# Neighbourhood, self and causal attention: values projected first, key stacks sent during the queries' projection

### What does this kernel compute?

```python
def na_attention(qkv_na, rpb):            # 8 heads of 32, window 7 x 7
    attn = jnp.einsum('bhijd,bhijkld->bhijkl', q * scale, kn) + bias[None]
    a = jax.nn.softmax(attn.reshape(B, HEADS, H, W, KS * KS), axis=-1)
    out = jnp.einsum('bhijkl,bhijkld->bhijd', a.reshape(...), vn)

def self_attention(qkv_self):             # 8 heads of 32, all 2304 positions
    a = jax.nn.softmax(jnp.einsum('bhnd,bhmd->bhnm', q * scale, k), axis=-1)
    out = jnp.einsum('bhnm,bhmd->bhnd', a, v)

# layer 0
qkv = _gn(x) @ W_qkv + b_qkv
x = x + jnp.concatenate([x_na, x_self], axis=-1) @ W_proj + b_proj
# layer 1: 8 heads of 64
q, k, v = _gn(x) @ Wq, _gn(x) @ Wk, _gn(x) @ Wv
att = q @ k.T / sqrt(64) + bias_t + bias_p          # masked, causal in T = 48
x = x + (softmax(att) @ v) @ Wo
```

### What does the change do?

The 12 steps of keys and queries now run all keys first, then all queries, in all three kinds of projection. In the neighbourhood projection the values come before them. SyncE sends values, bands and the keys' stacks as soon as each is there. Of the queries' stacks it sends the first before the barrier and the second behind it. In the causal projection the keys' stacks go out once the keys are split.

```diff
+QK = [(m, c) for m in (1, 0) for c in range(NCH)]      # m: 1 keys, 0 queries
 # SyncE
             def proj(kind, b, g):
                 gi = group_index(kind, b, g)
+                if kind == "na":
+                    hold(sp, s_pe, (gi + 1) * NV)
+                    sp.dma_start(v_d..., Pb...).then_inc(s_vs, 16)
+                    hold(sp, s_vs, (b * G0 + g + 1) * 16)
+                    for cw in range(CW):
+                        for r in range(BR):
+                            sp.dma_start(Vb[r * BW:(r + 1) * BW, cw * NB:(cw + 1) * NB, :], src)\
+                                .then_inc(s_vb, 16)
+                    hold(sp, s_lo, gi * (2 * NCH) + NCH)
+                    for j in range(2):
+                        stack_keys(j, g * H0 + j)
+                elif kind == "causal":
+                    hold(sp, s_lo, gi * (2 * NCH) + NCH)
+                    for j in range(H1):
+                        stack_keys1(j)
                 hold(sp, s_lo, (gi + 1) * (2 * NCH))
                 if kind == "self":
                     queries(0)
...
                 elif kind == "causal":
-                    for j in range(H1):          # KH, KL, QH, QH of head j
-                        ...
+                    stack_queries1(0)
                 else:
-                    for j in range(2):
-                        stack(j, g * H0 + j)
-                    hold(sp, s_pe, (gi + 1) * NV)
-                    ...                          # v_d, wait, 12 loads of Vb
+                    stack_queries(0)
+            def stack_keys1(j):
+                for i, src in enumerate((KH, KL)):
+                    sp.dma_start(KST[D1 * i:D1 * i + D1, j, :], src[D1 * j:D1 * j + D1, :])
+            def stack_queries1(j):
+                for i in range(2):
+                    sp.dma_start(QS[D1 * i:D1 * i + D1, j, :], QH[D1 * j:D1 * j + D1, :])
+            def stack_keys(j, h):
+                for i, k in enumerate((KH, KL, KH, KL)):
+                    sp.dma_start(KST[D0 * i:D0 * i + D0, slot, :], k[r, :])
+                sp.dma_start(TT[:, j % 2], tt_d[h])
+            def stack_queries(j):
+                for i, q in enumerate((QH, QH, QL, QL)):
+                    sp.dma_start(QS[D0 * i:D0 * i + D0, slot, :], q[r, :])
             def na(b, g):
+                stack_queries(1)
                 weights(g + 1)
                 for j in range(2, H0):
...
-                    stack(j, g * H0 + j)
+                    stack_keys(j, g * H0 + j)
+                    stack_queries(j)
             def causal(b, g):
+                stack_queries1(1)
                 weights(g + (2 * G0 + 1))
 # TensorE (ScalarE and VectorE in the same order)
             def proj(kind, b, g):
-                for c in range(NCH):
-                    for m in (1, 0):
-                        n = 2 * c + (1 - m)
+                if kind == "na":
+                    values(kind, gi)
+                for n, (m, c) in enumerate(QK):
                     ...
+                if kind != "na":
+                    values(kind, gi)
```

More of the change, by code:

```diff
@@ L581, in proj @@
                 gi = group_index(kind, b, g)
+                if kind == "na":
+                    hold(sp, s_pe, (gi + 1) * NV)
+                    sp.dma_start(v_d.rearrange("(t p) n -> p t n", p=P),
+                                 Pb[:, 0:T].rearrange("p (t n) -> p t n", n=P)).then_inc(s_vs, 16)
+                    hold(sp, s_vs, (b * G0 + g + 1) * 16)
+                    for cw in range(CW):
+                        for r in range(BR):
+                            src = bass.AP(v_d.tensor, (r * HW + COL0[cw]) * P,
+                                          [[P, BW], [BR * HW * P, NB], [1, P]])
+                            sp.dma_start(Vb[r * BW:(r + 1) * BW, cw * NB:(cw + 1) * NB, :], src)\
[7 more added lines that the diff above has]
+                        stack_keys1(j)
                 hold(sp, s_lo, (gi + 1) * (2 * NCH))
@@ L591, in proj @@
                 elif kind == "causal":
-                    for j in range(H1):
[L593 to L599, removed]
-                else:
-                    for j in range(2):
-                        stack(j, g * H0 + j)
-                    hold(sp, s_pe, (gi + 1) * NV)
[L605 to L613, removed]
@@ L615, in stack @@
-            def stack(j, h):
+                    stack_queries1(0)
+                else:
+                    stack_queries(0)
+            def stack_keys1(j):
+                for i, src in enumerate((KH, KL)):
+                    sp.dma_start(KST[D1 * i:D1 * i + D1, j, :].bitcast(F32),
+                                 src[D1 * j:D1 * j + D1, :].bitcast(F32)).then_inc(s_stk[j], 16)
+            def stack_queries1(j):
+                for i in range(2):
+                    sp.dma_start(QS[D1 * i:D1 * i + D1, j, :].bitcast(F32),
+                                 QH[D1 * j:D1 * j + D1, :].bitcast(F32)).then_inc(s_stk[j], 16)
@@ L617, in stack @@
+            def stack_keys(j, h):
                 r, slot = slice(D0 * j, D0 * j + D0), j % 2
-                for i, (q, k) in enumerate(((QH, KH), (QH, KL), (QL, KH), (QL, KL))):
+                for i, k in enumerate((KH, KL, KH, KL)):
                     sp.dma_start(KST[D0 * i:D0 * i + D0, slot, :].bitcast(F32), k[r, :].bitcast(F32))\
-                        .then_inc(s_stk[slot], 16)
-                    sp.dma_start(QS[D0 * i:D0 * i + D0, slot, :].bitcast(F32), q[r, :].bitcast(F32))\
@@ L624, in stack @@
                     "o p (r c) -> p (o r) c", c=28)).then_inc(n_tt[j % 2], 16)
+            def stack_queries(j):
+                r, slot = slice(D0 * j, D0 * j + D0), j % 2
+                for i, q in enumerate((QH, QH, QL, QL)):
+                    sp.dma_start(QS[D0 * i:D0 * i + D0, slot, :].bitcast(F32), q[r, :].bitcast(F32))\
+                        .then_inc(s_stk[slot], 16)
             def keys(j):
@@ L748, in proj, with values @@
                 pe.wait_ge(s_w, gi * 16 + 16)
-                for c in range(NCH):
-                    for m in (1, 0):
-                        n = 2 * c + (1 - m)
[L752 to L760, removed]
+                if kind == "na":
+                    values(kind, gi)
+                for n, (m, c) in enumerate(QK):
+                    if (m, c) == (0, 0):
+                        pe.wait_ge(s_ws, gi + 1)
+                    if n >= 3:
+                        pe.wait_ge(s_lo, gi * (2 * NCH) + (n - 2))
+                    for k in range(KC):
+                        last = mm(SC[:, (n % 3) * 512:(n % 3) * 512 + CH], Wg[:, k, m * P:(m + 1) * P],
+                                  XN[:, k, c * CH:(c + 1) * CH], start=(k == 0), stop=(k == KC - 1))
+                    last.then_inc(s_pq, 1)
+                if kind != "na":
+                    values(kind, gi)
+            def values(kind, gi):
                 v0 = gi * NV
@@ L1017, in proj @@
                 gi = group_index(kind, b, g)
-                for n in range(2 * NCH):
-                    c, m = n // 2, 1 - n % 2
+                if kind == "na":
+                    values(kind, gi)
+                for n, (m, c) in enumerate(QK):
                     act.wait_ge(s_pq, gi * (2 * NCH) + (n + 1))
```

### Where does the old version spend its time?

The page is one execution under the profiler, slowest core; times in us unless marked ns, Lnnn a source line. Parts: engine busy times, 40 slices in busy tenths (PEclk is TensorE's granted clock), DMA queues, the critical chain, the costliest instruction groups (busy, mean ns, idle before and its releaser), DMA issues.

```text
span 5295.4 us, 82752 instructions
## 1 busy us (share of the span) xinstructions
PE 4691.5 (89%) x27056; PEld 3431.8 (65%) x27056; DVE 2321.1 (44%) x5902; ACT 2200.7 (42%) x3958; POOL 339.4 (6%) x364
## 2 busy tenths in 40 slices
PE   3779899799989999999967789998998799999998
PEld 2668444444458787878747665545444587878786
DVE  3434566266434343434235346644663443434342
ACT  1445344244415353535316434442444153535352
POOL 0323000000000000000004220000000000000000
PEclk8889899899999999999988889998999899999999
DMA  3432100100030101010143420001000301010102
GB/s 125 107 70 49 33 10 8 40 10 10 12 94 20 27 17 30 14 33 11 31 147 82 92 54 8 10 5 43 10 10 22 101 1 43 1 43 1 43 1 72
DMA packets 87810, 203.62 MB, mean 38 GB/s; under 512 B 13640, under 2 KB 60616, under 8 KB 76112
## 3 DMA queue, kind: packets, MB, share of 16 engines
q1 hardware_dynamic: 87376, 198.20, 14.9%
HBM read 59.44 MB, written 34.91 MB: 18 GB/s over the span
## 4 chain that ended last, share of the span: by engine, by line
PE 76%; SPq 7%; DVE 7%; issue 6%; ACT 2%; DMA 1%; DVEq 1%; POOL 0%; ACTq 0%; POOLq 0%
PE SC L712 35%; PE OV L712 27%; PE TP L931 6%; DVE cmax L1334 4%; PE TP L712 3%; PE TP L811 2%; SPq L598 1%; SPq L638 1%; SPq L595 1%; SPq L629 1%; SPq L621 1%; SPq L619 1%; PE TP L857 1%; PE TP L960 1%; DMA v_d<-Pb 1%
## 5 line engine op out<-in xcount | busy, mean ns | idle before, releaser
L712 PE MATMUL OV<-VC,PT 128*128 128x129 f32 (+2 forms) x5856 | 826.5, 279 | 6.3 <-DVE YT L1370 3.9
L712 PEld LDWEIGHTS OV<-VC,PT 128*128 128x128 f32 (+2 forms) x5856 | 739.5, 190 | 61.4 <-DVE YT L1370 24.9
L712 PE MATMUL SC<-KST,QS 128*128 128x512 f32 (+10 forms) x1396 | 615.6, 444 | 184.6 <-SPq L431 122.2
L1356 DVE TENSOR_REDUCE cmax<-SC 128x1 f32<-128x512 f32 (+7 forms) x848 | 497.5, 593 | 636.6 <-PE SC L712 631.6
L1082 ACT ACTIVATE Pb<-SC 128x768 f32<-128x768 f32 x520 | 417.0, 811 | 627.9 <-PE SC L712 319.0
L1098 ACT ACTIVATE Pb<-SC,nmax 128x512 f32<-128x512 f32 (+7 forms) x848 | 505.7, 609 | 325.3 <-PE TP L931 244.8
L1334 DVE TENSOR_REDUCE cmax<-TP 128x1 f32<-128x512 f32 (+1 forms) x940 | 562.9, 624 | 139.3 <-PE TP L712 135.2
L1105 ACT ACTIVATE PT<-TP 128x512 f32<-128x512 f32 (+2 forms) x848 | 455.5, 539 | 404.9 <-PE OV L712 373.9
L712 PE MATMUL SC<-XN,Wg 128*128 128x384 f32 x1536 | 526.2, 506 | 72.3 <-issue 38.6
L712 PEld LDWEIGHTS SC<-XN,Wg 128*128 128x128 f32 x1536 | 303.7, 199 | 287.7 <-issue 99.2
L931 PE MATMUL TP<-ident,Pb 128*128 128x128 f32 (+2 forms) x2928 | 456.5, 276 | 20.6 <-ACT PT L1105 18.6
(11 more groups left out here) (134 smaller groups left out, 5733.1 us busy)
## 6 DMA issues: line engine op xcount, KB each, us to landing
res<-res_d SPq DMA_DIRECT2D x96, 192.0 KB, 2.3
QS<-QH SPq DMA_DIRECT2D x32, 576.0 KB, 10.4
KST<-KH SPq DMA_DIRECT2D x48, 288.0 KB, 5.5
Wg<-in_wgrp SPq DMA_DIRECT2D x17, 768.0 KB, 7.3
KST<-KL SPq DMA_DIRECT2D x40, 288.0 KB, 5.4
YT<-in_x SPq DMA_DIRECT2D x6, 1536.0 KB, 10.7
res_d<-XN SPq DMA_DIRECT2D x6, 1536.0 KB, 5.7
QS<-QH SPq DMA_DIRECT2D x32, 288.0 KB, 5.5
```

What stands on the lines that cost most here:

```text
L712: return nc.tensor.matmul(*args, skip_group_check=True, **kw)
L1356: nc.vector.tensor_reduce(cmax[:, m + c:m + c + 1], SC[:, o:o + L1_CHUNKS[n % NT][c][1]], AX.X, ALU.max).then_inc(c_cm, 1)
```

### What were the times without the change?

| | before |
|---|---|
| median of 3 runs | 5297.09 us |
| profiled execution: time, span | 5297.2 us, 5295.4 us |
| mean granted TensorE clock | 0.949 of full speed |
| TensorE busy | 4691.5 us (89%) |
| VectorE busy | 2321.1 us (44%) |
| ScalarE busy | 2200.7 us (42%) |
| GpSimd busy | 339.4 us (6%) |
| chain that ended last: PE, SPq, DVE, issue | 76%, 7%, 7%, 6% |

### What was predicted before the run?

TensorE carries 89% of the span but idles 122.2 us in 12 gaps waiting for SyncE at the projections' ends. Savings of 48 us (neighbourhood) and 16 us (causal) sum to 64 us, giving 5231 us, range 5208 to 5258.

### What happened to the run time?

New time over old: 0.9819, so faster.

The changed kernel takes 5200.06 us (median of 4 runs, 5198.04 to 5204.64) against 5296.50 us of the kernel before in the same comparison: ratio 0.9819, interval 0.9802 to 0.9836, 96 us less.

The account below looks back on a forecast made before the run.

Parts of the forecast that it names:

- The main cause: End of each projection: TensorE waits 122.2 us in 12 gaps for SyncE to reach the barrier.
- TensorE's own end: Neighbourhood projection: queries and keys take 31.22 us, values 16.24; the order of products does not move the end at 344.8.
- the neighbourhood gap: Ahead of the neighbourhood scores: they start near 356 instead of 368.39, about 12 us earlier, 48 us in four groups.
- the tables' head start: Neighbourhood stage: the bias tables, which start at the barrier, get a head start; no size given.
- the causal gaps: Ahead of the causal scores: gap of 3.34 us, six issues leave it, 2 us less each, 16 in eight groups.
- may spare a few slow matmuls: Behind the gaps: shorter gaps may spare a few slow matmuls; no size, outside the 64 us sum.
- A rival: Causal gap without transfers: slow matmuls come from transfers in flight; clock stays at 1.0, only the gap's growth is added.
- The way to a slower kernel: Query stack queues behind bands and keys, issues at 2.6 us: 4 us late four times, 5313 us; chance of slower 0.02.

### Why was the prediction right in its mechanism and short in its sum?

**The main cause held.** Before the change TensorE finished a projection and then stood idle until SyncE had sent the stacks (queries and keys as the scores read them) and, in a neighbourhood group, had stored the values, waited for them and sent the bands (the values read back): 23.6 to 24.7 us in a neighbourhood group, 3.15 to 3.34 us in a causal one. The change moves most of these issues under the products. In the profiled executions the four neighbourhood groups take 67.4 us less and the eight causal groups 32.3 us less. With the neighbourhood part alone put back the kernel took 5267.19 us instead of 5200.06 us, with the causal part alone put back 5234.13 us: 67 and 34 us. By the ratios to the kernel before, which was some 6 us slower beside these two runs, they are 63 and 29 us. Either way the two make up the gain of 96 us within the few us by which runs scatter. Within the neighbourhood part, putting only the values back behind queries and keys cost 38 us. The 29 us that remain belong to the stacks: the keys' stacks that leave the end of the projection, and the second query stack that now goes behind the barrier; no run parts these two.

**Right: TensorE's own end does not move.** The forecast had queries, keys and values take the same 47.3 us in either order. They take 47.3 us in both traces of the second group.

**Mis-sized: the neighbourhood gap, 12 us less forecast, 14.1 us less measured in the second group and 14.7 us on average.** The forecast placed behind the last product a split (1.5 us), four query transfers (5 us) and a landing (5.5 us), 12 us in all. The gap measured 9.46 us (23.59 before): 1.6 us to the first issue, 3.65 us of issues, and scores 4.2 us behind the last issue's end. The landing itself was as read, 5.53 us, but a landing is counted from the start of its issue; adding it behind the end of all issues counted the last issue twice. The issues also took 0.9 us each and not the 1.3 us assumed, which was the mean over a run of 18: the first two, behind 4.3 us without an issue, went out in 1.15 us together.

**Left at no price: the tables' head start, about 2.2 us per group.** The forecast saw that GpSimd's bias tables, which VectorE adds to the scores, start at the barrier and so ahead of the scores, and put no number to it. In the kernel before, tables and scores began together; VectorE waited 1.45 us for a table at its second addition, and TensorE waited 1.34 and 1.08 us for the softmax of the first pieces. After the change the tables begin 3.36 us ahead of the scores, and TensorE waits once, 0.86 us. When the tables of the changed kernel were made to start with the scores, TensorE waited 1.80 and 1.08 us, and the groups took 2.6 us longer on average, 0.5 us of it because the tables began a little later than they had before the change. Of the 2.2 us, 1.6 are TensorE's shorter waits (2.42 us before, 0.86 after). The rest goes with the granted clock: over the ten microseconds from the first score it averaged 0.50 before the change and in the run with late tables, against 0.64 in the changed kernel. That kernel took 5212.02 us, but the runs scatter enough that only the trace makes this case.

**Left at no price, and the largest miss: the clock behind the causal gaps. 2 us less per group forecast, 4.0 us less measured.** The gap shrank as forecast, by 2.1 us on average. The forecast said only that shorter gaps "may spare a few slow matmuls", outside the sum. They were nearly as dear as the gap: 15.5 us in the eight groups, against 16.8 us for the gaps. Behind the first group's gap of 3.34 us TensorE's granted clock averaged 0.66 of full speed over 9.4 us, that is, the lower of its two levels (1.2 and 2.4 GHz) for some two thirds of them; behind the 1.15 us left it stayed at 1.00, and the first 18 products took 2.78 us instead of 4.96. A rival was that the transfers in the gap slowed the products. It fell: when SyncE was kept from the barrier without a transfer in flight, the gap was 3.56 us with a DMA share of 0.00, the clock over the ten microseconds behind it was 0.71, the first 18 products took 4.96 or 4.97 us in all eight groups, and the kernel took 5236.12 us. Of the 38.7 us that this added to the causal groups, 19.3 were the gaps and 19.4 the slow products, 2.4 us a group. The clue stood in the trace before: one of its eight causal groups shows 2.78 us for the same 18 products, with the clock at 1.00 behind a gap of 3.18 us that was full of transfers (DMA share 1.01). From those products to the next stage that group took 207.2 us, like a group after the change, while the first one took 210.3 us. Why this one group kept its clock is not shown.

The Trainium skill, "TensorE: Matmul & The Clock Gate", section "Why this matters for your kernels", advises against idle gaps between bursts of matmuls because the array falls back to half clock. The traces here agree in all but that one group, with 2.4 us lost per gap in the causal stage when SyncE was kept idle.

**The way to a slower kernel did not come.** It needed the query stack to queue behind bands and keys, so that scores would begin later than before. The ten key and table transfers were issued from 314.68 to about 326.1 (1.1 us each, where this way needed 2.6), the last product ended near 328.8, and the query stack landed within 5.5 us of its issue.

**Sum, corrected.** Neighbourhood, four groups: 58.6 us of gaps and 8.8 us behind them make 67.4, where the forecast had 48 and nothing. Causal, eight groups: 16.8 us of gaps, 13.9 us in the first 18 products and 1.6 us elsewhere in the groups make 32.3, where the forecast had 16. The slow products come to less than eight times 2.4 us because one group before had kept its clock and two had lost less (4.23 and 4.34 us for the first 18 products).

### What carries over to other kernels?

Price an idle gap of TensorE by its length and by what the granted clock does behind it: here a gap of 3.3 to 3.6 us mostly cost some 2 us more in slow products, one of 1.15 us cost nothing more. Count a landing from the issue's start, and ask which other engine starts at the same barrier, since a wait left over on one engine can hide that engine's start. Before reordering products, list what the DMA sequencer does behind the last one: whatever does not need the last product's result can go ahead of it.

### What did the runs show of the hardware that was not expected?

- Granted clock: behind gaps of 3.15 to 3.34 us at the start of a causal group it fell in seven of eight groups of the kernel before, and behind gaps of 3.56 us in all eight with an idle SyncE; behind gaps of 1.15 us the first 18 products ran at full speed in all eight groups. Transfers in flight made no difference (0.68 over ten microseconds with them, in the run with the causal part put back, and 0.71 without). The length of the gap does not decide it alone: of two gaps of 3.18 us in the kernel before, the clock stayed at 1.00 behind one and averaged 0.71 behind the other. In the neighbourhood stage the clock is low for a while in both kernels: 0.50 in the ten microseconds behind the gap of 23.59 us, 0.64 in those behind the gap of 9.46 us, and 0.50 behind a gap of 9.41 us when the tables were made to start with the scores.
- Issue of transfers between SBUF tiles, 288 KB each: the first two behind a pause of SyncE take 0.5 to 0.6 us each. This was so with idle DMA engines (the query transfers at 330.42, DMA share 0.01 just before) and with busy ones (the keys' at 314.68, DMA share 0.86 just before, with the last bands issued at 310.87). Later issues of the same run took up to 1.6 us. The 18 issues of the kernel before filled 23.5 us, with the DMA engines at a share of 0.97 to 1.03 in most of it: SyncE's time at the end of a projection was largely the pace of the transfers themselves.
